# ACT's copy of a turned tile ahead of the spreads, PE's turn two steps later

### What is the reference?

```python
e = jnp.stack([tbl_n[ids[:, n]] for n in range(32)], axis=1)      # 1024 x 32 x 16
xk, outs = e, []
for W in (W0, W1, W2):                                            # 32 x 32 x 64, then 32 x 64 x 64 twice
    xk = relu(einsum('bmd,bhd,mhk->bkd', e, xk, W))
    outs.append(sum(xk, axis=2))
h = concatenate([concatenate(outs, axis=1), dense_ctx], axis=1)
h = maximum(h @ W_top1 + b_top1, 0)
h = maximum(h @ W_top2 + b_top2, 0)
y = h @ W_top3
```

### What does the change do?

ACT copies a turned tile at the front of its step, ahead of `relu` and the spreads of that step. PE still turns tile 1 in step 5, group 1; the tiles from 2 on are turned in step 4i, group 1, in place of step 4i - 2, group 2. SyncE stores the lines of every tile but the first at the front of step 4i, ahead of that step's loads; this was so for tile 1 only.

```diff
--- before.py
+++ after.py
@@ -271,12 +271,9 @@
                 for c in range(PPT):
                     eng.wait_ge(gathered[c], 16 * TPC * tile)
 
-        def turn_at(p, g):
-
-            if p == PPT + 1:
-                return 1 if g == 1 else None
-            tile = (p + 2) // PPT
-            return tile if g == 2 and (p + 2) % PPT == 0 and 2 <= tile < TILES else None
+        def turn_in(p):
+
+            return 1 if p == PPT + 1 else p // PPT if p % PPT == 0 and 2 <= p // PPT < TILES else None
 
         block = ctx.enter_context(nc.Block())
 
@@ -349,8 +346,8 @@
             def step(tile, j):
                 t = PPT * tile + j
 
-                if t == PPT:
-                    store_lines(1)
+                if 0 < tile < TILES and j == 0:
+                    store_lines(tile)
                 if in_range(t):
                     if j == 0:
                         wait_stored(tile)
@@ -360,8 +357,6 @@
                         load_x4(t)
                     if t >= SLOTS:
                         load_xb(t)
-                if turn_at(t, 2):
-                    store_lines(turn_at(t, 2))
 
                 nxt = tile + 2
                 if nxt < TILES:
@@ -513,6 +508,9 @@
             def step(tile, j):
                 p = PPT * tile + j
                 t1, t2 = p - 2, p - 4
+                if turn_in(p):
+                    copy_lines(turn_in(p), 0)
+                    copy_lines(turn_in(p), 1)
                 if in_range(t1):
                     relu(0, tile + (j - 2) // PPT, (j - 2) % PPT, l1_done, t1 + 1, acc1, True)
                     spread(0, t1, (j - 2) % PPT, 0)
@@ -522,10 +520,6 @@
                     spread(0, t1, (j - 2) % PPT, 1)
                 if in_range(t2):
                     spread(1, t2, j, 1)
-                for g in (1, 2):
-                    if turn_at(p, g):
-                        copy_lines(turn_at(p, g), 0)
-                        copy_lines(turn_at(p, g), 1)
                 parts = tower1_parts(p)
                 for g in parts:
                     if g < GROUPS - 1:
@@ -807,8 +801,8 @@
                             layer1(p - 2, j % 2)
                     elif g < GROUPS - 1 and in_range(p - 2):
                         layer1(p - 2, j % 2, range(2 * g, min(2 * g + 2, L1_TILES)))
-                    if turn_at(p, g):
-                        turn(turn_at(p, g))
+                    if turn_in(p) and g == 1:
+                        turn(turn_in(p))
                     if in_range(p - 3) and in_range(p - 5):
                         both_layers(p, j % 2, g)
                     elif in_range(p - 3):
```

### What does the profiler show before the change?

How to read it: one execution, slowest core, us unless ns; L and a number is a source line. 1 busy time by engine, 2 the same in 40 slices (tenths; PEclk the granted TensorE clock), 3 DMA queues, 4 the chain that set the end, 5 groups by cost and what they waited for, 6 DMA issues and landing times.

```text
span 696.1 us, 8529 instructions
## 1 busy us (share of the span) xinstructions
PE 601.4 (86%) x3134; PEld 268.2 (39%) x3134; DVE 589.9 (85%) x292; ACT 309.2 (44%) x547; POOL 476.9 (69%) x383
## 2 busy tenths in 40 slices
PE   7835970699999989898989899998999999999998
PEld 7723530243333333333433333333333333333443
DVE  5526990299999999999999999999999999999930
ACT  0302450055555555555555544554455555555412
POOL 7777850888888888888888888888894545420220
PEclk9976995699999999999999999999999999999999
DMA  9599218587677766786668766866676655400000
GB/s 295 130 224 244 45 33 194 134 194 152 139 141 173 172 140 140 164 170 126 131 147 172 142 136 135 188 135 127 137 186 134 137 134 136 112 1 0 1 1 0
DMA packets 71595, 92.21 MB, mean 132 GB/s; under 512 B 12241, under 2 KB 33697, under 8 KB 71426
## 3 DMA queue, kind: packets, MB, share of 16 engines
q1 hardware_dynamic: 63970, 89.71, 55.5%
q0 software_dynamic: 7584, 1.96, 3.8%
HBM read 82.72 MB, written 8.92 MB: 132 GB/s over the span
## 4 chain that ended last, share of the span: by engine, by line
POOL 38%; issue 24%; DVE 20%; PE 11%; DMA 3%; ACT 1%; SPq 1%; POOLq 0%; DVEq 0%; ACTq 0%
POOL rows L387 22%; DVE z L637 20%; POOL zacc L402 5%; POOL z L442 5%; PE acc_l L768 4%; POOL z L446 3%; DMA x<-wheel 2%; PE acc_l L753 2%; POOL rows L424 2%; PE acc_l L779 2%; DMA rows<-tbl,ids_sb 1%; PE xk L734 1%; POOL zacc L406 1%; SPq L324 1%; ACT xk L497 1%
## 5 line engine op out<-in xcount | busy, mean ns | idle before, releaser
L637 DVE TENSOR_TENSOR z<-xb,xk 128x2048 f32<-128x2048 f32 x256 | 564.5, 2279 | 60.4 <-PE acc_l L768 42.0
L768 PE MATMUL acc_l<-z,w_sb 128*64 128x512 f32 x1920 | 438.2, 598 | 22.8 <-DVE z L637 22.7
L387 POOL DMA_INDIRECT rows<-tbl,ids_sb x224 | 216.3, 966 | 65.0 <-issue 64.0
L768 PEld LDWEIGHTS acc_l<-z,w_sb 128*64 128x64 f32 x1920 | 151.7, 137 | 261.6 <-issue 259.8
L442 POOL TENSOR_TENSOR z<-x,xb 128x2048 f32<-128x2048 f32 x29 | 132.1, 4555 | 61.1 <-DMA xb<-wheel 37.7
L479 ACT ACTIVATE r<-acc_l 64x256 f32<-64x256 f32 x72 | 27.3, 379 | 313.5 <-PE acc_l L753 272.8
L497 ACT ACTIVATE xk<-r 32x512 f32<-32x512 f32 x256 | 151.6, 592 | 15.2 <-DVE z L637 11.5
L753 PE MATMUL acc_l<-z,w_sb 128*64 128x256 f32 x640 | 90.1, 392 | 49.0 <-issue 28.8
L753 PEld LDWEIGHTS acc_l<-z,w_sb 128*64 128x64 f32 x640 | 54.0, 141 | 105.4 <-issue 76.9
L493 ACT ACTIVATE xk<-r 64x512 f32<-64x512 f32 x128 | 76.3, 596 | 6.1 <-DVE z L637 3.6
L402 POOL TENSOR_TENSOR zacc<-zacc,r 128x512 f32<-128x512 f32 (+1 forms) x32 | 41.0, 1280 | 45.9 <-ACT r L483 30.8
(11 more groups left out here) (65 smaller groups left out, 130.1 us busy)
## 6 DMA issues: line engine op xcount, KB each, us to landing
xb<-wheel SPq DMA_DIRECT2D x64, 1024.0 KB, 8.6
wheel<-lines SPq DMA_DIRECT2D x32, 256.0 KB
x<-wheel SPq DMA_DIRECT2D x124, 64.0 KB
rows<-tbl,ids_sb POOLq DMA_INDIRECT x237
xb<-pack SPq DMA_DIRECT2D x1, 1152.0 KB, 10.0
w_sb<-w_cin SPq DMA_DIRECT2D x2, 512.0 KB, 8.3
ids_wide<-ids_picked SPq DMA_DIRECT2D x1, 640.0 KB, 5.2
xb<-pack SPq DMA_DIRECT2D x1, 640.0 KB, 7.5
```

The source lines that it names most:

```text
L387: pool.indirect_dma_start(out=rows[:, tile % 2, n, :], out_offset=None, in_=tables[n], in_offset=bass.IndirectOffsetOnAxis(ap=ids_sb[:, n: ...
L637: nc.vector.tensor_tensor(z[:, n, g % 2, :, :], xb[:, s, v0:v0 + GROUP, :], xk[n][:, u, :].unsqueeze(1).broadcast_to([P128, GROUP, COLS]), ...
L768: last = nc.tensor.matmul(acc[bank][HID * n:HID * (n + 1), :], weights[n][:, k, :], z[:, n, g % 2, v, :], start=k == 0, stop=k == 2 * MT - 1)
```

### How long did it take before?

| | before |
|---|---|
| time, median of 3 runs | 697.78 us |
| the profiled execution, its time / its span | 697.86 us / 696.1 us |
| PE busy | 601.4 us (86%) |
| VectorE (DVE) busy | 589.9 us (85%) |
| GpSimd (POOL) busy | 476.9 us (69%) |
| ScalarE (ACT) busy | 309.2 us (44%) |
| chain that ended last | POOL 38%, issue 24%, DVE 20%, PE 11%, DMA 3%, ACT 1% |

### What was predicted before the run?

Where the change acts first, the prediction took one serial chain to bound the kernel, headed by ACT's late copy of the second tile. 697.8 - 13 = 684.8 us, late turns costing 0 to 0.5 us; range 680.5 to 690.5 us.

### Faster or slower?

Change in run time: -1.7%.

| | before | after |
|---|---|---|
| time, median | 697.13 us (696.38 to 698.0, 4 runs) | 684.99 us (684.26 to 685.68, 4 runs) |
| ratio after / before, 95% interval | | 0.9825 [0.9806, 0.9844] |
| the profiled execution, its time / its span | 697.86 us / 696.1 us | 684.26 us / 682.5 us |
| VectorE's idle time while tile 1 is on its way | 30.19 us | 16.69 us |
| GpSimd's first products of tile 1 start at | 122.95 us | 109.36 us |

The kernel became 1.75% faster, about 12 us.

The account below looks back on a forecast made before the run.

Parts of the forecast that it names:

- The size of the gain: Tile 1: ACT's copy starts 14.1 us earlier, less 1 us for stores meeting the gathers; about 13 us off VectorE's idle time.
- Nothing else holds the chain: Second tile: only the late copy holds the chain that long; PE, the DMA queue and GpSimd have done their earlier work.
- ACT had nothing else to do: After the turn in the second tile: ACT is free to copy, since PE makes its next input after the turn.
- What PE saves at the later turns buys almost nothing: Later tiles: PE's saved waits for gathered rows buy almost nothing, since GpSimd works nearly without a gap until the gathers end.
- The late turns cost little: From the third tile on: loads ready at 409.8 us against 411.60, slack about 2 us; six late turns cost 0 to 0.5 us.
- The way to the other side: Stores ahead of loads make GpSimd wait 3 us beyond the slack at six boundaries: 18 us back, near 703 us; slower 0.04.

### Why was the prediction right?

**The main cause.** ACT's copy of tile 1 to `lines` starts 0.7 us after PE's turn in place of 14.8 us after it, and the store, the loads and GpSimd's layer-1 products that hang on it start 13.6 us sooner (109.36 us in place of 122.95), 12.7 us of it counted from the turn. The profiled span became 13.6 us shorter, the median time 12.1 us. With this copy alone moved to the front of its step, and all else as before, the kernel took 685.44 us, against 684.99 us with the whole change and 697.13 us before (696.95 us when run again beside it); with all of the change but this copy it took 696.43 us. With the copy put halfway, between the layer-1 relu and the spreads, it took 690.31 us.

**The size of the gain** (forecast: the copy 14.1 us sooner, less 1 us because its stores would meet the gathers) was right. The copy came 14.07 us sooner, counted from the turn. From the copy to the first load it took 1.17 us longer, and the stretch to GpSimd's products 0.20 us longer, so 1.4 us came off where 1 us was forecast, and VectorE's idle time fell by 13.5 us where 13 was (12.7 us, and 0.8 us by which VectorE resumed sooner after GpSimd's products). GpSimd issued gathers from 88.93 to 98.65 us in the kernel after, while the stores of 86.88 us were under way; before, its gathers had ended at 99.55 us, ahead of the stores of 101.84 us. In the two kernels whose stores come behind the gathers (the one before, and the one with all of the change but the copy of tile 1) the copy is 5.9 us ahead of the first load, in the four whose stores meet the gathers 6.8 to 8.2 us. That the gathers are what slowed the stores is argued from this; no run took the gathers away. That the forecast time, 684.8 us, lies within 0.2 us of the measured 684.99 is in part luck: the medians differ by 12.1 us and not by 13, and the time before came out at 697.13 us, where the forecast started from 697.8.

**Nothing else holds the chain** (PE, the DMA queue and GpSimd had done their earlier work) was right: with the copy at the front, halfway and behind the spreads, GpSimd's products start 23.8, 30.4 and 36.5 us after the turn, and the time follows. A floor is not far, though: GpSimd's gathers end at 98.65 us, 10.7 us before its products start.

**ACT had nothing else to do** was right. It idled 8.09 us ahead of the relu of that step before; after the change it waits 4.99 us behind the copy for the same relu, which it started at 92.22 us against 93.11 us. The Trainium skill says in "PSUM — Partial Sum Buffer", section "Engine vs sequencer instructions", that ScalarE's queue is strictly first in, first out. The trace before agrees: the tile was turned by 87.1 us, and the copy started at 101.22 us, at the end of the spreads that stood ahead of it.

**What PE saves at the later turns buys almost nothing** was right. PE's 6.6 us of waits for gathered rows are gone, but its waits for GpSimd's products and the relu beside them grew from 7.3 to 12.5 us, VectorE's short waits stay (11.8 us before, 11.7 us after), and all of the change but the copy of tile 1 gave a ratio to before of 0.9996 [0.9986, 1.0006]. The reason is GpSimd. Counted from GpSimd's start of tile 1's products, the rest of the span is 573.0 to 573.4 us in the five kernels in which no store was put off, with early turns or late ones. In the stretches of the timelines that were read while it gathers, GpSimd goes from one instruction to the next with gaps of at most 0.31 us, and four pairs take it 72.8 us in both kernels (products at 338.80 and 411.60 us before, at 325.28 and 398.11 us after). VectorE's 32 products of four pairs last 70.5 us (reckoned from 20 of them, 44.05 us), so it is close behind. By the Trainium skill, "Perfetto Trace Analysis", section "Identifying the Most-Contended Engine", the engine with the highest occupancy is to be optimized first (PE aside, which it judges by other measures). Over the whole span VectorE has 87% and GpSimd 70%, and from 136 to 500 us, nearly all of it while GpSimd gathers, VectorE is busy 355.74 of 364 us and GpSimd 317.34. The measurement decides otherwise here: the gaps between GpSimd's gathers do not count as busy, and no other instruction of GpSimd starts in them.

**The late turns cost little** (forecast: a slack of about 2 us, and 0 to 0.5 us of cost) was right in the cost and too cautious in the slack. Nothing could be measured of a cost. With the stores of the tiles from 2 on put off by another 7 to 9 us, the kernel took 702.11 us, and by GpSimd's waits the slack was 2.8 us in tile 2 and 6.0 us in tile 5. The term was mis-sized because it took the 15.8 us from the first load to the products, read from tile 1, for every tile. Where GpSimd was made to wait for the loads of later tiles, that length was 9.8 us (tile 2) and 10.5 us (tile 5, the one the forecast was worked out for). In tile 1 the loads of `xb` are issued ahead of those of `x4`, in the later tiles behind them; that this order makes the difference is argued, no run tried it.

**The way to the other side** (each of six boundaries makes GpSimd wait) did not come about in tiles 2 to 6 of the changed kernel. In tile 7 GpSimd does wait longer than before, 15.69 us in place of 8.49, but VectorE runs on there without a gap. With the stores put off the way shows itself to be real: GpSimd waits 14.2 us in tiles 2 to 6, VectorE 4.4 us in tile 7, and the kernel took 702.11 us.

### What carries over to other kernels?

A copy that feeds a store and loads again heads a long chain; in an engine's program it belongs where its input becomes ready, ahead of work whose input comes later, above all at the start, where no other tile covers the chain. To find what sets the end, subtract the start of each engine's first steady work from the span in several variants: the engine for which the rest stays the same is likely the one that bounds. Before a producer is moved later because its early place waits, count the slack on the consumer's side; here the waits that were saved bought nothing, and the slack was 2.8 us in the tightest of five tiles.

### What did the hardware show beside?

VectorE resumed 12.7 us after GpSimd's products started in the kernel before, but 11.9 us after them in the changed one. The granted clock of PE shows it, in stretches of time (start:end, length; busy us of PE, its weight loads, VectorE, ACT and GpSimd with their counts; then PE's clock as a share of full speed, the DMA share and GB/s). Before:

```profile
129.00:131.00 2.00, 2.00 (x10) 1.11 (x10) 0.00 (x0) 0.00 (x0) 1.70 (x2) 0.50 0.81 240
131.00:133.00 2.00, 2.00 (x6) 0.53 (x4) 0.00 (x0) 0.00 (x0) 1.39 (x3) 0.50 0.60 105
133.00:135.00 2.00, 2.00 (x11) 0.74 (x9) 0.00 (x0) 0.00 (x0) 1.49 (x2) 0.88 0.09 8
```

and after:

```profile
115.00:117.00 2.00, 1.82 (x10) 1.21 (x12) 0.00 (x0) 0.00 (x0) 1.55 (x3) 0.50 0.75 242
117.00:119.00 2.00, 2.00 (x10) 0.72 (x8) 0.00 (x0) 0.00 (x0) 1.40 (x2) 0.68 0.66 145
119.00:121.00 2.00, 2.00 (x12) 0.66 (x10) 0.00 (x0) 0.00 (x0) 1.69 (x2) 1.00 0.10 13
```

PE had idled 28.82 us before and 16.12 us after, came back at 0.50 (1.2 of 2.4 GHz) in both, and reached full clock sooner in the changed kernel (1.00 from 119 us on, where the kernel before still has 0.88 from 133 to 135 us). PE's 16 products after its restart took 5.10 us before and 4.29 us after, and these 0.8 us are what VectorE's restart differs by. The end did not move with it: span less the start of GpSimd's products is 573.15 and 573.14 us. Why the clock rose sooner was not looked into; the length of PE's idle time alone does not decide it, since with all of the change but the copy of tile 1 PE idled 28.69 us and VectorE resumed 11.86 us after GpSimd's products.
